# Pass two of attention: weights read from the message tile at a fixed address, one register load a slot on VectorE

## The edit

VectorE's multiply (`weigh`) takes the exponentials from the message tile, where ScalarE has copied them, at an address known when the program is built, and waits for that copy (`p_copied`) in place of `p_ready` and `b_product`; the register read for it is gone. The register for the add is read once a slot right after the add before it, without limits given, and so is ScalarE's register in `copy_p`. VectorE's wait for the spills ahead of the loop is gone.

```diff
                     def copy_p(k):
-                        needed = act.value_load(pair_needed[0:1, k:k + 1], min_val=1, max_val=PAIRS)
+                        needed = act.value_load(pair_needed[0:1, k:k + 1])
                         if k >= 4:
                             act.wait_ge(b_product, k - 3)
...
-                    for j in range(2):
-                        v.wait_ge(spilled[j], (spills + 1 - j) // 2 * 16)
-
                     def weigh(k):
-                        needed = slot_needs(v, k)
-                        v.wait_ge(p_ready, min(k // (GT // 2) + 1, TGROUPS))
+                        v.wait_ge(p_copied, k + 1)
                         j = k % RING
                         v.wait_ge(edge_in[j // 2], edge_count(k // 2))
-                        if k >= 4:
-                            v.wait_ge(b_product, k - 3)
-                        p = weights[:, bass.ds(needed - 1, 1), :, :].rearrange("p o j h -> p (o j) h").unsqueeze(3).to_broadcast([P, 2, HEADS, HC])
+                        p = msg[:, k % 4, :, DM:WM].unsqueeze(3).to_broadcast([P, 2, HEADS, HC])
...
-                    def add(k):
-                        at = slot_block_of(v, k)
+                    def add(k, at):
                         v.wait_ge(b_product, k + 1)
...
+                    at = bass.ds(v.value_load(pair_blocks[0:1, 0:1]), 1)
                     for k in range(PSLOTS + 2):
                         if k < PSLOTS:
                             weigh(k)
                         if k >= 2:
-                            add(k - 2)
+                            add(k - 2, at)
+                            if k - 1 < PSLOTS:
+                                at = bass.ds(v.value_load(pair_blocks[0:1, k - 1:k]), 1)
```

## The program it belongs to

```python
kj = k[src] + e
alpha = jnp.einsum('ehc,ehc->eh', q[dst], kj) * scale
amax = jax.ops.segment_max(alpha, dst, num_segments=n)
expa = jnp.exp(alpha - amax[dst])
asum = jax.ops.segment_sum(expa, dst, num_segments=n)
alpha = expa / (asum[dst] + 1e-16)
msg = (v[src] + e) * alpha[..., None]
out = jax.ops.segment_sum(msg, dst, num_segments=n)
```

## The kernel as it stood

| | |
|---|---|
| median of 3 runs | 2764.47 us |
| the profiled execution | 2763.54 us |
| its span | 2761.8 us |
| TensorE matmul busy | 2094.7 us (76%) |
| VectorE busy | 1644.1 us (60%) |
| GpSimd busy | 1100.4 us (40%) |
| ScalarE busy | 866.3 us (31%) |
| mean granted TensorE clock | 0.879 |
| pass two's slot loop: first matmul to last | 1789.7 to 2110.9 us |

### Profiler output for the unedited kernel

One profiled execution on the slowest core, in us unless ns is written; L12 is line 12 of the kernel. 1 busy time (PEld: TensorE's weight loads), 2 busy tenths in 40 slices (PEclk: granted clock), 3 DMA queues, 4 the chain that ended last, 5 costly groups with the idle time before them and its releaser, 6 DMA issues. The chain is left out here.

```text
span 2761.8 us, 46161 instructions
## 1 busy us (share of the span) xinstructions
PE 2094.7 (76%) x7871; PEld 1340.8 (49%) x7871; DVE 1644.1 (60%) x3864; ACT 866.3 (31%) x2411; POOL 1100.4 (40%) x1198
## 2 busy tenths in 40 slices
PE   2797777776997999986677777567664269977996
PEld 1343334433445777775555555455553135534553
DVE  4324998988227777776466666644446355545555
ACT  0122443443221111111488787533331111000001
POOL 0002777776106777771477777433331010000000
PEclk9899999999998999998899999755555689998998
DMA  3234555554337887882576666422221202221211
GB/s 119 87 134 167 172 172 167 171 172 145 130 144 240 238 245 238 237 240 79 161 196 194 193 187 193 134 76 75 76 77 46 51 15 60 52 65 35 60 45 37
DMA packets 301332, 367.62 MB, mean 133 GB/s; under 512 B 75147, under 2 KB 246995, under 8 KB 295296
## 3 DMA queue, kind: packets, MB, share of 16 engines
q1 hardware_dynamic: 181152, 166.13, 19.6%
q0 software_dynamic: 47952, 131.00, 16.7%
q10 hardware_dynamic: 71968, 67.71, 7.5%
HBM read 252.06 MB, written 113.34 MB: 132 GB/s over the span
## 5 line engine op out<-in xcount | busy, mean ns | idle before, releaser
L684 POOL DMA_INDIRECT ring<-table,tile_index x666 | 639.3, 960 | 593.2 <-POOLq L1490 390.9
L733 PE MATMUL ps<-ring,onehot 128*128 x1488 | 420.9, 406 | 101.8 <-SPq L712 55.1
L775 ACT ACTIVATE code_hot<-iota_s,count_code 128x321 bf16<-128x321 f32 x492 | 248.3, 556 | 588.3 <-DVE counts L799 332.1
L684 POOL DMA_INDIRECT ring<-kv_table,tile_index x333 | 315.0, 946 | 178.4 <-issue 86.8
L733 PEld LDWEIGHTS ps<-ring,onehot 128*128 128x128 f32 x1488 | 266.7, 196 | 200.9 <-issue 168.0
L1558 PE MATMUL ps<-w_rel,rel_tt 128*128 128x512 f32 (+1 forms) x720 | 302.0, 575 | 0.3 <-DVE rel_tt L1576 0.2
L1362 PE MATMUL ps<-kve,onehot 128*128 128x132 f32 x744 | 224.8, 458 | 98.1 <-issue 85.0
L799 DVE SCALAR_TENSOR_TENSOR counts<-counts,count_keep,ps 128x321 uint16<-128x321 uint16 x492 | 268.3, 545 | 16.6 <-issue 0.6
L758 DVE TENSOR_TENSOR sums<-ps,sums 128x257 f32 (+1 forms) x372 | 206.6, 556 | 111.2 <-PE ps L738 90.7
L1362 PEld LDWEIGHTS ps<-kve,onehot 128*128 128x128 f32 x744 | 174.0, 323 | 148.9 <-issue 93.8
L1717 DVE TENSOR_TENSOR sums<-count_in 128x512 f32<-128x512 uint16 x200 | 222.1, 1124 | 30.5 <-PE ps L1663 29.3
(11 more groups left out here) (252 smaller groups left out, 2784.7 us busy)
## 6 DMA issues: line engine op xcount, KB each, us to landing
features<-in_edge_attrs SPq DMA_DIRECT2D x166, 256.0 KB
table<-ring SPq DMA_DIRECT2D x40, 1024.0 KB, 3.8
count_store<-counts ACTq DMA_DIRECT2D x123, 321.0 KB
count_in<-count_store SPq DMA_DIRECT2D x320, 80.2 KB, 1.9
ring<-ve_store SPq DMA_DIRECT2D x93, 256.0 KB
ve_store<-kve ACTq DMA_DIRECT2D x46, 512.0 KB
ring<-table,tile_index POOLq DMA_INDIRECT x666
radial<-in_edge_attrs SPq DMA_DIRECT2D x166, 64.0 KB
```

The costliest lines, as they stand in the source:

```text
L684: pool.indirect_dma_start(ring[:, t % (2 * PRING), 0:table.shape[1]], None, table, bass.IndirectOffsetOnAxis(ap=tile_index[:, column, t:t ...
L733: ins = pe.matmul(ps[:, s % BANKS, 0:width], onehot[:, 2 * s % RING + j, :], ring[:, at, 0:width].rearrange("p o c -> p (o c)"), start=j = ...
L775: act.activation(code_hot[:, k % 8, :], iota_s[:, 0:ASTEP], ACT.Sigmoid, bias=count_code[:, k:k + 1], scale=SHARP).then_inc(a_hot_ready, 1)
```

## Timing with the edit

Run time went down by 4.7%.

The change takes 2635.18 us (median of 4 runs, 2632.94 to 2637.63); the kernel before, on the same chip, 2765.33 us. The ratio is 0.9525, 95% interval 0.9505 to 0.9544: 130 us less. The profiled execution took 2637.0 us, its span 2635.3 us.

What follows compares the result with a forecast made beforehand. The prediction took VectorE's sequencer to bound pass two's slot loop: a slot falling from 1.72 to 1.00 us, mostly at the high clock, saves 134 us over 186 slots, so 2764 - 134 = 2630 us, range 2605 to 2684.

Steps and rivals of the forecast that it cites:

- VectorE's sequencer, not its 0.71 us of computing and not TensorE, sets the slot: Pass two's slot loop: VectorE's sequencer sets the 1.72 us slot; VectorE computes 0.71 us, TensorE's matmuls end in 1.22 us.
- 0.97 us is near 0.71 us of work and a partly hidden load: VectorE's slot after the change: 1.72 - 0.75 = 0.97 us, near its 0.71 us of work plus one partly hidden load.
- the read ahead of the multiply goes, with its address: Before VectorE's multiply in each slot: the whole register load goes, 0.303 + 0.190 us and its address.
- the 0.190 us of bounds before the add go as well: Before VectorE's add in each slot: 0.190 us of bounds work goes, while one register load is left.
- a load hides in part behind the operation ahead of it: VectorE's slot loop: a 0.303 us register load begins as the operation ahead of it starts, so that part hides.
- TensorE would hold the slot at 1.05 to 1.3 us if its clock stayed low, or be granted 2.4 GHz: Slot's four matmuls: at the low clock TensorE sets 1.05 to 1.3 us; at 2.4 GHz VectorE sets 0.97 us.
- the multiply's new wait for ScalarE's copy costs nothing: VectorE's multiply: copy may run four slots ahead, so nothing counted; if late, 1.8 us a slot, 2779 us; slower 0.02.

## Afterwards

### Why the prediction was right

The forecast was 2630 us, in a range of 2605 to 2684; measured were 2635.18 us. The main cause is the register read ahead of the multiply: VectorE's sequencer, whose rows in the trace are register loads, register operations and waits, set the length of every slot, and with that read gone a slot fell from 1.72 to 0.99 us, 186 times. With only the multiply changed, so that it reads no register and takes its weights at a fixed address, the kernel took 2622.8 us, 142 us less than before; with one register read put back into that kernel, its value unused, it took 2736.1 us. So 113 of the 142 us hang on the read itself. The other 28 went with the address worked out from the register and with a longer wait.

Point by point:

- That VectorE's sequencer, not its 0.71 us of computing and not TensorE, sets the slot: right. Its rows do not overlap, and the slot is their sum plus 0.04 us for each instruction: 1.713 us from 12 instructions before, 0.994 us from 9 after. The same sum gave 0.93 us for the change with limits on VectorE's register (measured 0.934) and 1.56 us with the unused read put back (1.551). The computing adds nothing to it, so the prediction's remark that 0.97 us is near 0.71 us of work and a partly hidden load is a coincidence.
- That the read ahead of the multiply goes, with its address: right, but worth more than was counted. Forecast were 0.303 + 0.190 us and 0.07 us of small operations, 0.56 us together. With the multiply alone changed the slot fell by 0.78 us, from 1.713 to 0.937.
- That the 0.190 us of bounds before the add go as well, because no limits are given: wrong, and this is the step that failed. They were done all the same, at the line that uses the register, with a second assertion. Putting VectorE's limits back made the kernel 14 us faster (2621.0 us). The sum came out near by luck, because two errors met: 0.19 us counted as gone that stayed, with 0.06 us more for the second assertion, against 0.21 us too little counted for the multiply's read, most of it the 0.04 us around each removed instruction.
- That a load hides in part behind the operation ahead of it, so that one load a slot ahead is partly hidden: wrong. With the register for the add read early, and nothing else changed, the kernel took 2767.2 us, ratio 1.0011 (1.0001 to 1.0020). The load does run beside VectorE's computing, before as after; but it is the sequencer that is full, and in the traces it does one thing at a time.
- That TensorE would hold the slot at 1.05 to 1.3 us if its clock stayed low, or be granted 2.4 GHz: the clock rose, and the first half was too high. The granted clock was 0.50 in the loop before and 1.00 from 1800 us on after the change; a slot's four matmuls took 1.22 us and now take 0.69. TensorE was busy without a gap from the first matmul, at 1793.45 us, until the rise, which came after 1797 us; later in the loop it was busy for 67.5 of 100 us, and the clock stayed at 1.00. The rise did not make the gain: TensorE waited ahead of 182 of 185 slots before, and in those first microseconds its matmuls took 0.89 us a slot, mostly at 0.50, less than VectorE's 0.99. No run shows a whole loop of short slots at the low clock.
- That the multiply's new wait for ScalarE's copy costs nothing: right within what shows. After the first slots the copy was done 1.4 us or more before the multiply that waits for it, and the profile puts 8.2 us of VectorE's idle time in the whole loop down to it, 2.0 of them before the first multiply.

### What to carry to other kernels

Where an engine looks idle with no releaser between short operations, add up its sequencer's rows over one turn of the loop, with a gap for each instruction: if the sum is the period, look for instructions to take out. Here that gave 142 us, and moving one gave nothing. Leaving the limits out of a register read did not take the bounds work away where the register then served as an index; the trace tells whether it went or moved. A value that another engine has already copied to a place known when the program is built needs no register.

### What was not expected of the hardware

- One register read from SBUF cost VectorE 0.30 us for the load, 0.19 us for the bounds, 0.023 us an assertion, and about 0.04 us for each of these between the rows. Put back alone it took 113 us over 186 slots, more than the computing it was for (0.42 us a slot, 79 us). The Trainium skill, DMA: Bandwidth & Descriptors, section Latency and other measured facts, gives about 600 ns as the least for a `tensor_load`. In the slot loop VectorE's took 0.296 to 0.323 us and ScalarE's 0.272 us at the least, so the traces differ from the page, and they decide.
- With VectorE's registers gone altogether the slot was 0.755 us in the mean of the loop (1.02 us in the change), and the kernel took 2582.2 us. That run sends sums to fixed blocks, so it shows a bound and not a kernel to use.
